# The last feed-forward's rows split by token and turned by DMA, in a gated cross-attention block with routed experts

## The chip, the cores and the metric

One program runs on one core of one Trainium2 chip. The metric is the device time of a run in microseconds (us); a profiled execution adds the span, from the first to the last instruction that the hardware profiler records.

## The reference, cut to what matters

Two layers act on x, 4 sequences of 1024 tokens of width 256. Layer 0 is a cross-attention to 77 context rows and a feed-forward of 8 routed experts plus a shared one. Layer 1 is another cross-attention and a dense feed-forward with integer weights. The change is in that last step:

```
x = x + tanh(g_xattn[0]) * xattn0(layernorm(x), ctx)
x = x + tanh(g_ffn[0])   * moe(layernorm(x))              # 8 experts, top 2, and a shared expert
x = x + tanh(g_xattn[1]) * xattn1(layernorm(x), ctx)
n = layernorm(x)                                          # "n4" in the kernel
h = silu(n @ wg.T) * (n @ wu.T)                           # wg, wu: 768 x 256, integers / 127
x = x + tanh(g_ffn[1])   * (h @ wd.T)                     # wd: 256 x 768
```

## The kernel before, in words

The 4096 tokens are 8 units of 512 (`NG`, 4 tiles of 128 rows, `GT`), two units to a sequence (`GB`). The program is written per engine, each engine's instructions in an order set out by hand, with semaphores between them. Three stages follow one another: layer 0's attention, routing and shared expert (to about 190 us), 40 expert tiles or pairs of tiles (to about 410 us), and layer 1 (the rest). Layer 1 begins with a prologue that also finishes shared-expert work left over (`late_up`, `late_down`), and then runs a loop over the 4 sequences b (`for b in range(B)` in each engine's block). Loop round b does the feed-forward of units 2b (c = 0) and 2b + 1 (c = 1) and, between its parts, the attention and layer norm of the next sequence's units u = 2(b + 1) and u + 1.

The feed-forward of a unit: `up3(b, c, m)` for m = 0 to 5 (L1836) multiplies gate and up weights with the normalized rows in transposed layout, [128 features, 2 halves k, 512 tokens], into PSUM banks 0 to 3. The rows stand as a sum of two fp16 parts, high (`m4Th`) and low (`m4Tl`), so each (gate or up, k) takes two matmuls of 512 columns: 8 matmuls for one m. `silu3` on ScalarE (ACT) reads the gate half, `hidden3` on VectorE (DVE, L2479) multiplies by the up half; up3(m) waits for hidden3(m - 2), whose banks it takes. `high3` (ACT) and `low3` (DVE) split the hidden rows, `down3` multiplies them with the down weights into the same banks 0 to 3, and `final` (DVE, L2493) adds the residual. The next unit's up3(m = 0) waits for the first half of that `final`, and so for its bank.

How a unit's rows come to that layout before the change: `residual3` and `stats4` (DVE), `rstd3` (GpSimd, POOL), `shift3` (DVE), `norm4` (ACT, L1087: 4 tiles, first and second half), which writes the rows by token into the one f32 buffer n4 (the profile drops buffer numbers, so there it is n). `t4(u)` (PE, L1814) turns them by 8 transposes of 128x128 into two PSUM banks; `copy_n4` (ACT, two copies at the helper's line L801) writes the fp16 high parts, `n4_low` (DVE, L2473, two) the low parts, from the banks. norm4(u + 1) waits only for t4(u). In the loop t4(u) stands ahead of `down3(b, 1, ...)` and t4(u + 1) behind it, right ahead of the next round's up3. In the prologue t4(0) stands between two parts of `late_down(2, ...)`, and t4(1) behind up3(0, 0, 0). On DVE the two n4_low of u + 1 and the gathered rows' additions `x2` stand between `final` and the next round's hidden3(b, 0, 0).

The SP queue (`block.sync`) issues plain DMAs: in the loop it stores a unit's output (`store_out`, L535) and, in round 1, loads the last sequence's rows (`load_a(3)`, L531). POOL issues the row gathers (L725), from `paced(2, 0, 3, 1)` on behind a count of hidden3's.

Of the kernel before, what the change touches and what calls it, by code (L numbers as in the profile page):

```python
# [47 lines left out]
def flamingo_kernel(nc, i, out):  # L48
    ctx = ExitStack()
    with ctx:  # L50
# [151 lines left out]
        m4Th = [c2.put(f"m4Th{c}", [P, KD, GT * P], F16) for c in range(GB)]  # L202
        m4Tl = [c2.put(f"m4Tl{c}", [P, KD, GT * P], F16) for c in range(GB)]
# [153 lines left out]
        def _(sp):  # L357
# [174 lines left out]

            def store_out(u):
                sp.wait_ge(sem("out_done"), 2 * (u + 1))
                sp.dma_start(rows(out, u), ost[u % GB]).then_inc(sem(f"out_out{u % GB}"), 16)  # L535
# [263 lines left out]
        def _(act):  # L799
# [317 lines left out]
            def copy_n4(u, ks=range(KD)):  # L1117
                act.wait_ge(sem("t4_done"), u + 1)
                if u >= GB:
                    act.wait_ge(sem("u3_done"), ML * (u - 1))  # L1120
                else:
                    act.wait_ge(sem("u_done"), MS * (NG + u + 2))
                for k in ks:
                    copy(m4Th[u % GB][:, k, :], bank[:, 6 - 2 * (u % GB) + k, :]).then_inc(sem("n4Th_done"), 1)
# [69 lines left out]
            copy_n4(0, (0,))  # L1194
            copy_n4(0, (1,))
            for b in range(B):
# [9 lines left out]
                if b == 0:  # L1206
                    copy_n4(1, (0,))
                high3(b, 0, 0)
                if b == 0:
                    copy_n4(1, (1,))  # L1210
# [46 lines left out]
                if nxt:  # L1257
                    copy_n4(u, (1,))
                if nxt:
                    norm4(u + 1, second)  # L1260
                if nxt:
                    copy_n4(u + 1, (0,))
                if nxt:
                    copy_n4(u + 1, (1,))
# [3 lines left out]
        def _(pe):  # L1268
# [507 lines left out]
            def t3(u, ks=range(KD)):  # L1776
# [3 lines left out]
                if u >= GB:  # L1780
                    pe.wait_ge(sem("n4Tl_done"), KD * GB * (u // GB))
# [26 lines left out]
            def t4(u):  # L1808
                pe.wait_ge(sem("n4_done"), GT * (u + 1))
                pe.wait_ge(sem("x3_done"), u + 1)  # L1810
                base = 6 - 2 * (u % GB)
                for k in range(KD):
                    for j in range(GT):
                        last = pe.transpose(bank[:, base + k, j * P:(j + 1) * P], n4[:, j, k * P:(k + 1) * P], ident)  # L1814
                last.then_inc(sem("t4_done"), 1)

            def up3(b, c, m):
                n = (b * GB + c) * ML + m
                if m < 2:
# [4 lines left out]
                    if m == 0:  # L1824
                        pe.wait_ge(sem("n4Th_done"), KD * (b * GB + c + 1))
# [6 lines left out]
                for q, w, k in order:  # L1832
                    if m == 0 and (q, w, k) == (1, 0, 0):
                        pe.wait_ge(sem("n4Tl_done"), KD * (b * GB + c + 1))
                    wt, part = (wgv, wuv)[w], (m4Th, m4Tl)[q]
                    last = mm(bank[:, 2 * (m % 2) + w, :], wt[:, k, m * P:(m + 1) * P], part[c][:, k, :],  # L1836
# [47 lines left out]
            t4(0)  # L1884
            late_down(2, 2, MS, range(2, GT))
            pe.wait_ge(sem("wint_in"), 48)
            for b in range(B):
# [3 lines left out]
                if b == 0:  # L1891
                    t4(1)
# [29 lines left out]
                if nxt:  # L1922
                    t4(u)
                down3(b, 1, False)
                down3(b, 1, True)
                if nxt:
                    t4(u + 1)
# [3 lines left out]
        def _(dve):  # L1931
# [537 lines left out]
            def n4_low(u, ks=range(KD)):  # L2469
                base = 6 - 2 * (u % GB)  # L2470
                for k in ks:
                    dve.wait_ge(sem("n4Th_done"), KD * u + k + 1)
                    tt(m4Tl[u % GB][:, k, :], bank[:, base + k, :], m4Th[u % GB][:, k, :], ALU.subtract)\  # L2473
# [275 lines left out]
```

## Time and profile before

| what | us |
|---|---|
| median of 3 runs (619.47 to 626.06) | 625.56 |
| the profiled execution: device time | 625.49 |
| its span | 623.7 |
| TensorE matmuls (PE) busy | 580.5 |
| VectorE (DVE) busy | 451.6 |
| ScalarE (ACT) busy | 382.7 |
| loop over sequences: first up3 starts | 449.5 |
| its rounds 1, 2 and 3 start | 497.46, 543.13, 587.61 |

The busy times are shares of work, not of the path: a matmul's record is longer than the time until the next can start (fp16 matmuls of 512 columns are recorded with 0.38 us and start 0.22 us apart). The chain that ended last passes through PE for 61% and DVE for 15% of the span.

### The profile page before, as it was taken

To read this page: it belongs to the slowest core of one execution; us is meant where nothing else is said; L and a number is where in the kernel's file an instruction comes from. 1 tells how busy PE (TensorE), PEld (TensorE's weight loads), DVE (VectorE), ACT (ScalarE), POOL (GpSimd) and SP (SyncE) were. 2 spreads that over 40 slices of the span, in tenths; PEclk is the share of its full clock that TensorE was granted. 3 is DMA by queue.
4 is the path that set the end of the run, shared out by engine and by line. 5 is a ranking of instruction groups with operands and counts; after the bars stand their busy time and mean duration, and the time that the engine had idled before them with its cause. 6 is when DMAs were issued, how large, how long until landed. Compare 5 with 4: busy or idle time off the path is not lost.

```text
span 623.7 us, 12672 instructions
## 1 busy us (share of the span) xinstructions
PE 580.5 (93%) x3830; PEld 462.6 (74%) x3830; DVE 451.6 (72%) x1236; ACT 382.7 (61%) x738; POOL 254.3 (41%) x284
## 2 busy tenths in 40 slices
PE   8899999997976999999999999789898989999997
PEld 7677887875755999999999997676645646655654
DVE  3888878775644777788788873386878798877755
ACT  5677778864623777777677763055584675674743
POOL 4345655453460034563343336657733640500000
PEclk9899999998998899999999999999999999999999
DMA  6334544352135866978979737552212241100000
GB/s 210 97 111 162 202 164 172 135 174 90 63 132 196 309 211 231 320 223 265 310 245 281 239 108 261 174 185 60 68 43 68 69 144 42 68 2 35 35 35 34
DMA packets 46322, 93.14 MB, mean 149 GB/s; under 512 B 7004, under 2 KB 16295, under 8 KB 45999
## 3 DMA queue, kind: packets, MB, share of 16 engines
q1 hardware_dynamic: 38185, 74.34, 34.9%
q0 software_dynamic: 7344, 17.97, 9.7%
q8 instruction: 32, 0.52, 0.4%
q14 instruction: 35, 0.29, 0.1%
q10 hardware_dynamic: 726, 0.02, 0.1%
HBM read 61.32 MB, written 32.17 MB: 150 GB/s over the span
## 4 chain that ended last, share of the span: by engine, by line
PE 61%; DVE 15%; issue 8%; ACT 6%; POOL 4%; another core or an unknown queue 4%; DMA 2%; SPq 0%; ACTq 0%; DVEq 0%; POOLq 0%
PE bank L1332 13%; PE bank L1334 12%; PE bank L1333 12%; PE bank L1836 6%; PE bank L1680 2%; PE bank L1857 2%; POOL yr L725 2%; PE bank L1858 2%; DVE st L2407 2%; DVE g3l L2484 2%; PE bank L1318 2%; DVE sl L2479 2%; PE bank L1296 1%; DVE xa L2398 1%
## 5 line engine op out<-in xcount | busy, mean ns | idle before, releaser
L677 POOL TENSOR_TENSOR yg<-yg,b 128x512 f32<-128x512 f32 x31 | 45.6, 1471 | 98.2 <-ACT yg L801 98.2
L628 POOL DMA_INDIRECT rows_by_expert<-n,pos x64 | 63.7, 995 | 53.1 <-DVE pos L2138 36.6
L725 POOL DMA_INDIRECT yr<-expert_out,out_row x64 | 65.6, 1025 | 28.1 <-issue 19.5
L1332 PE MATMUL bank<-xTh,wph 128*128 128x256 f32 x248 | 73.7, 297 | 1.5 <-DVE xTl L2326 0.9
L1836 PE MATMUL bank<-m4Th,wint 128*128 128x512 f16 x192 | 69.0, 380 | 5.4 <-DVE sl L2479 3.3
L1334 PE MATMUL bank<-xTh,wpl 128*128 128x256 f32 x248 | 71.3, 287 | 0.0
L1333 PE MATMUL bank<-xTl,wph 128*128 128x256 f32 x248 | 71.2, 287 | 0.0
L1836 PE MATMUL bank<-m4Tl,wint 128*128 128x512 f16 x192 | 68.8, 379 | 0.0
L2300 DVE TENSOR_TENSOR wpl<-wraw,wph 128x1024 fp32r<-128x1024 f32 x40 | 49.0, 1226 | 14.3 <-ACT wph L801 13.8
L801 ACT ACTIVATE wph<-wraw 128x1024 fp32r<-128x1024 f32 x40 | 42.3, 1058 | 17.7 <-PE bank L1334 10.4
L1332 PEld LDWEIGHTS bank<-xTh,wph 128*128 128x128 f32 x248 | 48.6, 196 | 2.0 <-issue 1.3
L2479 DVE SCALAR_TENSOR_TENSOR sl<-bank,sl 128x512 f32<-128x512 f32 x48 | 33.1, 689 | 22.6 <-ACT sl L1134 22.4
L1333 PEld LDWEIGHTS bank<-xTl,wph 128*128 128x128 f32 x248 | 48.6, 196 | 0.0
L1334 PEld LDWEIGHTS bank<-xTh,wpl 128*128 128x128 f32 x248 | 48.5, 195 | 0.0
L1857 PE MATMUL bank<-wint,g3h 128*128 128x256 f16 x192 | 42.9, 273 | 1.4 <-DVE g3l L2484 0.8
L1134 ACT ACTIVATE sl<-bank 128x512 f32<-128x512 f32 x48 | 28.3, 590 | 25.1 <-PE bank L1836 24.0
L1858 PE MATMUL bank<-wint,g3l 128*128 128x256 f16 x192 | 42.8, 272 | 0.0
L1332 PE MATMUL bank<-w2h,hTh 128*128 x142 | 40.2, 283 | 1.3 <-DVE hTl L2356 1.3
L1087 ACT ACTIVATE n<-xa,nb,rs 128x256 f32<-128x256 f32 x64 | 34.1, 589 | 11.4 <-DVE nb L2424 11.0
L1333 PE MATMUL bank<-w2l,hTh 128*128 x142 | 40.1, 283 | 0.0
L1334 PE MATMUL bank<-w2h,hTl 128*128 x142 | 40.1, 283 | 0.0
L801 ACT ACTIVATE g3h<-sl 128x512 f16<-128x512 f32 x48 | 30.0, 625 | 16.2 <-DVE sl L2479 16.0
(352 smaller groups left out, 1726.4 us busy)
## 6 DMA issues: line engine op xcount, KB each, us to landing
wraw<-in_wexp SPq DMA_DIRECT2D x40, 512.0 KB
xg<-rows_by_expert SPq DMA_DIRECT2D x31, 256.0 KB, 4.0
expert_out<-yg SPq DMA_DIRECT2D x31, 256.0 KB, 2.7
x_shared<-x SPq DMA_DIRECT2D x8, 512.0 KB
xa<-x_shared SPq DMA_DIRECT2D x4, 1024.0 KB
out<-ost SPq DMA_DIRECT2D x8, 512.0 KB, 2.8
xin<-in_x SPq DMA_DIRECT2D x7, 512.0 KB, 3.7
stage<-in_wexp SPq DMA_DIRECT2D x8, 256.0 KB
```

The lines of the kernel that those rows point to most:

```text
L628: pool.indirect_dma_start(out=xs, out_offset=bass.IndirectOffsetOnAxis(ap=pos[p][:, k, j:j + 1], axis=0), in_=n2[p][:, j, :], in_offset=No ...
L677: pool.tensor_tensor(yg[u % 3], yg[u % 3], b2[:, bass.ds(e, 1), :].broadcast_to([P, 2, D]), ALU.add)\
L725: pool.indirect_dma_start(out=yr[:, c, k, j, :], out_offset=None, in_=ys, in_offset=bass.IndirectOffsetOnAxis(ap=out_row[:, b * GB + c, k, ...
L801: return act.activation(dst, src, ACT.Copy)
L1332: mm(o, ah, bh, start=first, stop=False)
L1333: mm(o, ah, bl, start=False, stop=False)
L1334: return mm(o, al, bh, start=False, stop=final)
L1836: last = mm(bank[:, 2 * (m % 2) + w, :], wt[:, k, m * P:(m + 1) * P], part[c][:, k, :], start=(q == 0 and k == 0), stop=(q == 1 and k == K ...
L1857: mm(bank[:, j, 0:D], g3h[:, k, t], wdv[:, k, :], start=(k == 0), stop=False)
L1858: last = mm(bank[:, j, 0:D], g3l[:, k, t], wdv[:, k, :], start=False, stop=(k == ML - 1))
L2300: tt(wpl[u % 2], wraw[u % 3], wph[u % 2], ALU.subtract).then_inc(sem("low_done0"), 1)
L2479: stt(sl3[n % 3], bank[:, 2 * (m % 2) + 1, :], HID_SCALE, sl3[n % 3], ALU.mult, ALU.mult).then_inc(sem("g3_done"), 1)
```

## The change: what it does

`norm4` still writes n4. ACT now makes the high part from n4 in SBUF by token, half a unit at a time (`high_n4(u, h)`, 2 of them), DVE the low part (`n4_low(u, (h,))`), both into a new buffer n4s[u % 2], [128, 4 tiles, high and low, 256]. When a half's low part is there, the SP queue issues two DMA transposes (`turn_rows`), one for each tile: 128 rows x 512 fp16 elements to 4 blocks of [128, 128] in `m4T`. Those are 4 DMAs of 128 KB for a unit, 32 in all. t4, its 64 PE transposes and the PSUM banks' use by them are gone; `t3` waits for `residual3` to have read its banks and no more. norm4(u + 1) now waits for both n4_low of u. up3(b, c, 0) waits for all four DMAs of its unit, where it waited for the high parts and, four matmuls later, for the low. In the loop high_n4(u) stands earlier on ACT than copy_n4(u) did, ahead of and behind high3(b, 1, 4), and the two n4_low(u) earlier on DVE, behind hidden3(b, 1, 4) and behind low3(b, 1, 4), instead of around `final`. SP issues turn_rows(0) and turn_rows(1) behind load_a(2), and in round b those of u and u + 1 between the two store_out.

```diff
-        m4Th = [c2.put(f"m4Th{c}", [P, KD, GT * P], F16) for c in range(GB)]
-        m4Tl = [c2.put(f"m4Tl{c}", [P, KD, GT * P], F16) for c in range(GB)]
+        m4T = [c2.put(f"m4T{c}", [P, 2 * KD, GT * P], F16) for c in range(GB)]
+        n4s = [c2.put(f"n4s{c}", [P, GT, 2, D], F16) for c in range(GB)]
...
+            def turn_rows(u, hs=range(2)):
+
+                if u >= GB:
+                    sp.wait_ge(sem("u3_done"), ML * (u - 1))
+                for h in hs:
+                    sp.wait_ge(sem("n4l_done"), 2 * u + h + 1)
+                    for j in (2 * h, 2 * h + 1):
+                        sp.dma_start_transpose(m4T[u % GB][:, :, j * P:(j + 1) * P],
+                                               n4s[u % GB][:, j, :, :].rearrange("p q d -> p (q d)"))\
+                            .then_inc(sem(f"n4T_in{u % GB}"), 16)
...
             load_a(2)
+            turn_rows(0)
+            turn_rows(1)
             for b in range(B):
                 if b == 1:
                     sp.wait_ge(sem("xa_in1"), 16)
                     load_a(3)
                 store_out(b * GB)
+                if b + 1 < B:
+                    turn_rows(b * GB + 2)
+                    turn_rows(b * GB + 3)
                 store_out(b * GB + 1)
...
             def norm4(u, tiles=range(GT)):
                 if u:
-                    act.wait_ge(sem("t4_done"), u)
+                    act.wait_ge(sem("n4l_done"), 2 * u)
...
+            def high_n4(u, h):
+
+                act.wait_ge(sem("n4_done"), GT * u + 2 * h + 2)
+                if u >= GB:
+                    act.wait_ge(sem(f"n4T_in{u % GB}"), 64 * (u // GB))
+                copy(n4s[u % GB][:, 2 * h:2 * h + 2, 0, :], n4[:, 2 * h:2 * h + 2, :]).then_inc(sem("n4h_done"), 1)
...
                 silu3(b, 1, 4)
+                if nxt:
+                    high_n4(u, 0)
                 high3(b, 1, 4)
+                if nxt:
+                    high_n4(u, 1)
                 silu3(b, 1, 5)
-                if nxt:
-                    copy_n4(u, (0,))
                 high3(b, 1, 5)
                 if nxt:
                     norm4(u + 1, first)
-                if nxt:
-                    copy_n4(u, (1,))
                 if nxt:
                     norm4(u + 1, second)
...
-            def t4(u):
...
                     if m == 0:
-                        pe.wait_ge(sem("n4Th_done"), KD * (b * GB + c + 1))
+                        pe.wait_ge(sem(f"n4T_in{c}"), 64 * (b + 1))
...
+            def n4_low(u, hs=range(2)):
+                for h in hs:
+                    j = slice(2 * h, 2 * h + 2)
+                    dve.wait_ge(sem("n4h_done"), 2 * u + h + 1)
+                    if u >= GB:
+                        dve.wait_ge(sem(f"n4T_in{u % GB}"), 64 * (u // GB))
+                    tt(n4s[u % GB][:, j, 1, :], n4[:, j, :], n4s[u % GB][:, j, 0, :], ALU.subtract).then_inc(sem("n4l_done"), 1)
...
                 hidden3(b, 1, 4)
+                if nxt:
+                    n4_low(u, (0,))
                 hidden3(b, 1, 5)
                 low3(b, 1, 4)
                 if nxt:
+                    n4_low(u, (1,))
+                if nxt:
                     shift3(1, u + 1)
                 low3(b, 1, 5)
                 if nxt:
                     x3_read(u + 1)
-                if nxt:
-                    n4_low(u, (0,))
                 final(b * GB + 1, (0,))
-                if nxt:
-                    n4_low(u, (1,))
                 final(b * GB + 1, (1,))
```

## Rows read from the trace of the kernel before

**Rows 1.** The page, part 1: busy us, share of the span, instructions of each engine.
```profile
PE 580.5 (93%) x3830; PEld 462.6 (74%) x3830; DVE 451.6 (72%) x1236; ACT 382.7 (61%) x738; POOL 254.3 (41%) x284
```

**Rows 2.** The chain that ended last, in layer 1: start us, us, what.
```profile
462.78 2.81 DMA yr<-expert_out,out_row
...
587.77 10.37 PE bank L1836 x48
```

**Rows 3.** Timeline, prologue into round 0: start us, us, engine, line, op, out<-in, xcount, idle before.
```profile
445.01 2.08 ACT L1087 ACTIVATE n<-xa,nb,rs 128x256 f32<-128x256 f32 x4 [3.24 <-DVE nb L2424]
...
447.14 1.09 PE L1814 MATMUL bank<-ident,n 128*128 128x128 f32 x8 [0.77 <-ACT n L1087]
...
448.90 1.29 DVE L2473 TENSOR_TENSOR m4Tl<-bank,m4Th 128x512 f16<-128x512 f32 x2 [0.37 <-ACT m4Th L801]
...
449.50 1.03 PE L1836 MATMUL bank<-m4Th,wint 128*128 128x512 f16 x4
...
454.40 0.69 DVE L2473 TENSOR_TENSOR m4Tl<-bank,m4Th 128x512 f16<-128x512 f32 x1 [0.77 <-ACT m4Th L801]
...
457.19 0.68 DVE L2479 SCALAR_TENSOR_TENSOR sl<-bank,sl 128x512 f32<-128x512 f32 x1
```

**Rows 4.** Timeline, end of round 1 and start of round 2.
```profile
536.13 0.69 DVE L2479 SCALAR_TENSOR_TENSOR sl<-bank,sl 128x512 f32<-128x512 f32 x1
...
538.01 0.69 DVE L2479 SCALAR_TENSOR_TENSOR sl<-bank,sl 128x512 f32<-128x512 f32 x1 [1.18 <-ACT sl L1134]
...
541.67 0.75 DVE L2493 SCALAR_TENSOR_TENSOR ost<-bank,fgain,xa 128x512 f32<-128x512 f32 x1 [0.99 <-PE bank L1858]
542.26 1.04 PE L1814 MATMUL bank<-ident,n 128*128 128x128 f32 x8
...
543.13 1.03 PE L1836 MATMUL bank<-m4Th,wint 128*128 128x512 f16 x4
...
546.83 0.68 DVE L2479 SCALAR_TENSOR_TENSOR sl<-bank,sl 128x512 f32<-128x512 f32 x1
```

**Rows 5.** Timeline, end of round 0 and start of round 1.
```profile
492.33 0.69 DVE L2479 SCALAR_TENSOR_TENSOR sl<-bank,sl 128x512 f32<-128x512 f32 x1 [1.18 <-ACT sl L1134]
...
497.46 1.03 PE L1836 MATMUL bank<-m4Th,wint 128*128 128x512 f16 x4
...
502.18 0.68 DVE L2479 SCALAR_TENSOR_TENSOR sl<-bank,sl 128x512 f32<-128x512 f32 x1
```

**Rows 6.** Timeline, end of round 2 and start of round 3.
```profile
586.15 0.75 DVE L2493 SCALAR_TENSOR_TENSOR ost<-bank,fgain,xa 128x512 f32<-128x512 f32 x1 [0.99 <-PE bank L1858]
...
587.61 1.03 PE L1836 MATMUL bank<-m4Th,wint 128*128 128x512 f16 x4
```

**Rows 7.** Line L801 on ACT and L2484 on DVE: ns min/median/max, first and last start.
```profile
L801 ACT ACTIVATE g3h<-sl x48: 612/626/631, 454.3 to 616.0; 128x512 f16<-128x512 f32 x48
L2484 DVE TENSOR_TENSOR g3l<-sl,g3h x48: 658/682/694, 459.4 to 616.7; 128x512 f16<-128x512 f32 x48
```

**Rows 8.** The page, part 3 (packets, MB, share of 16 engines) and part 6 (issue to landing).
```profile
q1 hardware_dynamic: 38185, 74.34, 34.9%
...
expert_out<-yg SPq DMA_DIRECT2D x31, 256.0 KB, 2.7
```

**Rows 9.** Timeline: a row gather of 128 KB; the SP queue's load of the last sequence.
```profile
462.78 0.95 POOL L725 DMA_INDIRECT yr<-expert_out,out_row  x1 [0.30 <-issue]
...
499.82 0.38 SPq L531 DMA_DIRECT2D xa<-x_shared  x1
...
510.18 0.88 DVE L2398 SCALAR_TENSOR_TENSOR xa<-yr,gate_all,xa 128x256 f32<-128x256 f32 x2
```

**Rows 10.** Stages: length, busy us (count) of PE, PEld, DVE, ACT, POOL, granted clock, DMA share, GB/s.
```profile
146.00:150.00 4.00, 0.74 (x4) 0.38 (x3) 0.75 (x1) 1.74 (x3) 0.96 (x1) 1.00 0.18 66
150.00:152.00 2.00, 2.00 (x9) 1.60 (x7) 0.88 (x2) 0.64 (x2) 0.00 (x0) 0.64 0.03 8
152.00:154.00 2.00, 2.00 (x7) 0.56 (x5) 1.41 (x4) 0.00 (x0) 0.00 (x0) 0.50 0.01 4
```

More of the change, by code:

```diff
@@ L1115, in softmax3 @@
                                    accum_out=ssum2[:, c:c + 1]).then_inc(sem("attn_done"), 1)
-            def copy_n4(u, ks=range(KD)):
-                act.wait_ge(sem("t4_done"), u + 1)
+            def high_n4(u, h):
+                act.wait_ge(sem("n4_done"), GT * u + 2 * h + 2)
                 if u >= GB:
[L1120 to L1124, printed above, removed]
+                    act.wait_ge(sem(f"n4T_in{u % GB}"), 64 * (u // GB))
+                copy(n4s[u % GB][:, 2 * h:2 * h + 2, 0, :], n4[:, 2 * h:2 * h + 2, :]).then_inc(sem("n4h_done"), 1)
             def silu3(b, c, m):
@@ L1193, in _ @@
             norm4(0, second)
-            copy_n4(0, (0,))
-            copy_n4(0, (1,))
+            high_n4(0, 0)
+            high_n4(0, 1)
             for b in range(B):
@@ L1206, in _ @@
                 if b == 0:
-                    copy_n4(1, (0,))
+                    high_n4(1, 0)
                 high3(b, 0, 0)
                 if b == 0:
-                    copy_n4(1, (1,))
+                    high_n4(1, 1)
                 silu3(b, 0, 1)
@@ L1257, in _ @@
                 if nxt:
-                    copy_n4(u, (1,))
-                if nxt:
                     norm4(u + 1, second)
                 if nxt:
-                    copy_n4(u + 1, (0,))
+                    high_n4(u + 1, 0)
                 if nxt:
-                    copy_n4(u + 1, (1,))
+                    high_n4(u + 1, 1)
         @block.tensor
@@ L1780, in t3 @@
                 if u >= GB:
-                    pe.wait_ge(sem("n4Tl_done"), KD * GB * (u // GB))
+                    pe.wait_ge(sem("x3_done"), GB * (u // GB))
                 for k in ks:
@@ L1806, in out3 @@
                            start=True, stop=True).then_inc(sem("o_done"), 1)
-            def t4(u):
[L1809 to L1815, printed above, removed]
             def up3(b, c, m):
@@ L1832, in up3 @@
                 for q, w, k in order:
[L1833 to L1836, printed above, removed]
+                    wt = (wgv, wuv)[w]
+                    last = mm(bank[:, 2 * (m % 2) + w, :], wt[:, k, m * P:(m + 1) * P], m4T[c][:, KD * q + k, :],
                               start=(q == 0 and k == 0), stop=(q == 1 and k == KD - 1))
@@ L1883, in _ @@
             late_down(2, 2, MS, range(2))
-            t4(0)
             late_down(2, 2, MS, range(2, GT))
@@ L1890, in _ @@
                 up3(b, 0, 0)
-                if b == 0:
-                    t4(1)
                 up3(b, 0, 1)
@@ L1921, in _ @@
                 up3(b, 1, 5)
-                if nxt:
-                    t4(u)
                 down3(b, 1, False)
                 down3(b, 1, True)
-                if nxt:
-                    t4(u + 1)
         @block.vector
@@ L2467, in x3_read @@
                 dve.wait_ge(sem("x3_half"), 2 * u + 2).then_inc(sem("x3_done"), 1)
[L2469 to L2473, printed above, removed]
-                        .then_inc(sem("n4Tl_done"), 1)
+            def n4_low(u, hs=range(2)):
[5 more added lines that the diff above has]
+                    tt(n4s[u % GB][:, j, 1, :], n4[:, j, :], n4s[u % GB][:, j, 0, :], ALU.subtract).then_inc(sem("n4l_done"), 1)
             def hidden3(b, c, m):
@@ L2678, in _ @@
                     x3_read(u + 1)
-                if nxt:
-                    n4_low(u, (0,))
                 final(b * GB + 1, (0,))
-                if nxt:
-                    n4_low(u, (1,))
                 final(b * GB + 1, (1,))
```

## The prediction

> **What bounds the kernel now.** I read the page first: PE is busy for 93% of the span [rows 1], so PE's order is the thread to follow. A busy share says nothing of whether an instruction lies on the path, so next came the chain of waits in layer 1, and then the timeline wherever the changed instructions stand: once in the prologue, and three times where one round of the loop meets the next.
>
> In round 0 the chain does not follow PE. It goes over a gather whose rows land at 462.78 + 2.81 = 465.6 us [rows 2], issued by POOL behind its variance of unit 3. That hangs on DVE's order: in it, after unit 0's first hidden product, come the low parts of unit 1 (454.40), the x2 of unit 3 and the second hidden product (457.19) without a gap, and then unit 3's statistics [rows 3]. So whatever delays unit 0's first up3 delays all of round 0. Where round 1 meets round 2, PE is the thread up to up3's start at 543.13, then DVE up to the hidden product at 546.83 [rows 4]. The meeting of rounds 0 and 1 has the same order, with 4.72 instead of 3.70 us from up3 to that product [rows 4, 5]. Behind round 2 there are no x2, and PE sets the pace from 587.61 on, with 48 matmuls of up3 in 10.37 us, 0.216 each [rows 2, 6].
>
> **PE loses 8 x 8 transposes.** One t4 holds PE for 0.87 us (542.26 to 543.13, [rows 4]), 7.0 us over 8 units. Not much of that is path. t4(u) at the end of a round runs while down3 waits for the hidden product of 536.13 to 536.82 [rows 4], so three of them are worth 0. t4(u + 1) runs while `final` frees the bank: it ends at 541.67 + 0.75 = 542.42, so up3 could start some 0.7 us sooner [rows 4]. t4(1) in the prologue and t4(0) are counted below.
>
> **ACT and DVE.** Work is the same in amount: an f16 copy out of SBUF takes 0.63 us and a subtraction 0.68 [rows 7], against 1.29 for two subtractions out of the bank [rows 3]; started back to back they are 0.60 apart. But their place changes. high_n4(u, 0) falls into ACT's wait for the product at 536.13 and costs nothing. high_n4(u, 1) stands ahead of silu3(b, 1, 5), so the product at 538.01 comes 0.5 later, and with it the second half of down3 and `final`, which then ends at 542.9: of the 0.7 above, 0.2 is left. norm4(u + 1) now waits for the second n4_low(u), since they share n4; DVE gets to it by 540.4 (538.01 + 0.5, then the product, low3(4) and itself: 2.4 after the old 538.01). With 2.1 for norm4 [rows 3] and 0.6 for a copy, unit u + 1's high part is there at 543.1, when `final` is done, so DVE does not stand for it: the next round's first hidden product may come 0.3 sooner in round 2. In round 1 I take 1.1 (that 0.3, and 0.8 of the 1.0 by which 4.72 exceeds 3.70, as wait for t4's copies), in round 3 0.2.
>
> **The wait that is new: the DMAs.** up3(b, c, 0) waits for four transposes. The trace has none, so I set two numbers. From the issue of one to its landing I take 2.7 us, the landing of 256 KB from SBUF [rows 8]. For the distance s between one and the next: at the least, 0.33 us or so, a plain DMA's issue on SP (0.38, [rows 9], is the nearest). At the most, 2.9: a DMA writes 4 x 128 runs of 256 B, 32 for each of 16 engines, and a packet of the SP queue took 0.349 x 623.7 x 16 / 38185 = 0.091 us on average, though for 1.9 KB [rows 8]. I take 1.25 us, the distance between two gathers of 128 rows and 128 KB (0.95 + 0.30, [rows 9]), the row nearest in size and number of rows. A DMA rate for transposes of 261 GB/s stands in the Trainium skill, page DMA: Bandwidth & Descriptors, Latency and other measured facts; by it 128 KB would take an estimated 0.5 us, and the sum would come to about +1.2.
>
> **The prologue.** norm4(0) ends at 447.1 [rows 3], the two copies at 448.3; DVE is free for n4_low(0, 0) at 448.53 (448.90 less the wait of 0.37, [rows 3]), so the halves are ready at 449.2 and 449.8. Four DMAs in a row land at 449.2 + 2.7 + 3s = 455.65. Nothing covers this: PE has the rest of late_down, which moves up by the missing t4(0), and then stands for over 6 us. After landing, 8 matmuls, the silu and the product take 3.1 us, and the low part of unit 1 starts at 458.75 instead of 454.40 (where t4(1) cost 0.77 of waiting, [rows 3]): +4.35. A pause has a second price. After 4 us in which PE was busy for 0.74, the granted clock was 0.64 and then 0.50, that is 1.2 of 2.4 GHz, for 2 us each [rows 10]; 2 x 0.36 + 2 x 0.50 = 1.7 us of work. Sum +6.05. Ends: s = 0.33 lands at 452.8 and gives +1.5 without the clock; s = 2.9 lands at 460.6 and gives +11.0.
>
> **The three meetings of rounds.** The second half is ready at 540.4, so the last DMA lands at 540.4 + 2.7 + s = 544.35 in round 2; by the same offset from the products at 492.33 and, 44.5 later than 538.01, 582.5, at 498.7 and 588.85 [rows 4, 5]. up3 may start without loss until its product would be late: 543.8 (546.83 - 0.3 + 0.7, less 3.46 for 16 matmuls of 0.216), 498.3 by the same rule in round 1, and 587.4 in round 3, where `final` sets it (586.15 + 0.5 + 0.75, [rows 6]). With the gains: round 1 +0.4 - 1.1 = -0.7, round 2 +0.55 - 0.3 = +0.25, round 3 +1.45 - 0.2 = +1.25. Sum +0.8; -1.1 for s = 0.33; for s = 2.9, where the first pair (ready 0.6 before the old product) holds up the second, +3.7, +4.7 and +5.7 = +14.1.
>
> **SP's queue.** turn_rows(3) stands ahead of store_out(1) and load_a(3). The load was issued at 499.82 and is used at 510.18 [rows 9]; it goes out at about 503 instead. 1 MB at the queue's rate (74.34 MB in 34.9% of the span, 341 GB/s, [rows 8]) and 2.3 to land need 5.4 us: 508.4, in time. Cost 0; if SP were held for the whole of each DMA at s = 2.9, about 5. The units u + 1 have some 20 us until their up3: 0.
>
> **Sum.** +6.05 + 0.8 = +6.85 on the profiled execution's 625.49 us (span 623.7, 1.8 around it), 0.07 below the median: 632.3 us.
>
> **Rivals.** *Quick landing, no change:* the DMAs follow each other within about 0.9 us. The plain issue of 0.38 and the small amount of data speak for it [rows 9], the many short runs against. At s = 0.33: +1.5 - 1.1 = +0.4, 625.9 us; below s = 1.15 the loss stays under 1%.
>
> *The transposes were path:* all 7.0 us of t4 come back, and the 0.8 of its copies, against 1.5 in the prologue: 619.2. The rows of t4(u), which ran inside another wait, speak against it [rows 4]. It needs s under 0.5.
>
> *Serial, slow transposes:* s = 2.9, the engines working through short runs at the mean packet's time: +11.0 + 14.1 = +25.1, 650.6 us. It decides from s = 2 on, where the first pair holds up the second (+8.3 + 6.0, 639.8). For a transpose of 128x128 by DMA the Trainium skill, page VectorE: DVE Perf Modes, The three transpose paths, lists 1309 ns; four in a DMA, one after the other, would be an estimated 5.2 us for s and +53, 679 us, the far end of this rival. No row here shows such a transpose.
>
> *It doesn't do what it says:* the transposes turn into element-wise copies, far over 650 us; it is counted with the serial case.
>
> **Numbers.** Forecast (s from 0.9 to 2, 630 to 640 us): 0.45. Quick landing: 0.35. Transposes were path: 0.07. Serial: 0.13. About 1% (6.3 us) is what a measurement of this kernel can tell from no change. Of the forecast's 0.45, 0.09 lies below s = 1.15. Slower: 0.36 + 0.13 = 0.49; within 1%: 0.35 + 0.09 = 0.44; faster: 0.07. The range, 621 to 645, leaves out the path case and most of the serial one; the likeliest case's own is 630 to 640.
>
> **What would show it.** PE's gap before the first up3 on m4T: 6 to 8 us, first start near 455.7; under 4 and the prologue step is wrong. The granted clock in the 4 us behind it at 0.5. The releaser of the first up3 of rounds 1 to 3: DMA, not `final`, and the latter's start 0.5 later than now against the round's product. DMA issue to landing 2.7 for the first of four, s between them. Unit 1's low parts without a wait. It would be wrong if s is under 0.9 or over 2, if the clock stays at 1.0 through the gap, or if the first transpose costs a set-up of its own.

## The result and the profile after

The changed kernel takes 639.81 us, median of 10 runs (637.65 to 644.11), against 626.14 us for the kernel before, median of 10 runs beside it (619.47 to 629.37): 1.023 times as long, 95% interval 1.019 to 1.027. The forecast was 632.3: the sign was right, the loss was 13.7 us where +6.85 was forecast. That 639.81 still lies within 621 to 645 is luck: that width stood for a distance between the DMAs of up to 2 us, and the distance turned out as assumed; other things made the kernel later.

Where does it come in? I took one mark of the timeline that is the same instruction in every kernel of this case, the start of norm4(0), ScalarE's first row of [rows 3], and read from it the first up3 of each round and the end of the span. Ahead of that mark all kernels here issue the same instructions.

| kernel (us behind the start of norm4(0)) | norm4(0) at | first up3 of round 0 | round 1 | round 2 | round 3 | end |
|---|---|---|---|---|---|---|
| before | 445.01 | 4.49 | 52.45 | 98.12 | 142.60 | 178.69 |
| after, less before | 448.71 | +6.29 | +11.31 | +12.43 | +12.21 | +12.27 |

So the part that was changed accounts for 12.27 us: over half arises in the prologue and 5.0 between the first up3 of rounds 0 and 1. The other 3.70 us between the two profiled spans lie ahead of the mark. In the 17 traces of this case norm4(0) starts anywhere from 440.96 to 450.53, with no relation to what was changed behind it, so I take these 3.70 for the spread of single executions; that is argued from the spread, not shown by an experiment. All the comparisons of traces below are made from the mark on.

From the page of the changed kernel: the span; busy us, share, instructions; queue; the group of up3's matmuls with mean ns and the idle time ahead of them.

```profile
span 639.7 us, 12582 instructions
...
PE 579.2 (91%) x3766; PEld 456.1 (71%) x3766; DVE 452.0 (71%) x1236; ACT 384.0 (60%) x738; POOL 253.4 (40%) x284
...
q1 hardware_dynamic: 55593, 78.54, 37.9%
...
L1839 PE MATMUL bank<-m4T,wint 128*128 128x512 f16 x384 | 91.1, 393 | 18.1 <-DMA m4T<-n4s 15.2
```

TensorE issues the 64 transposes less ([rows 1] has 3830) and is busy for nearly as long, since some of its matmuls run at half clock. The SP queue moves 4.2 MB more in 17,408 packets more than in [rows 8], 544 for each of the 32 DMAs. And there is an idle time that did not exist: 15.2 us in which PE waits for transposed rows.

Where those are, in PE's timeline (start us, us, what, in brackets the idle time before and what ended it):

```profile
459.49 7.22 PE L1839 MATMUL bank<-m4T,wint 128*128 128x512 f16 x24 [8.00 <-DMA m4T<-n4s]
...
512.47 8.03 PE L1839 MATMUL bank<-m4T,wint 128*128 128x512 f16 x24 [4.49 <-DMA m4T<-n4s]
...
559.26 5.34 PE L1839 MATMUL bank<-m4T,wint 128*128 128x512 f16 x24 [1.37 <-DMA m4T<-n4s]
...
603.52 6.64 PE L1839 MATMUL bank<-m4T,wint 128*128 128x512 f16 x30 [1.36 <-DMA m4T<-n4s]
```

Four waits, one for each round, and two of them have a sequel: 24 matmuls that take 5.34 us behind a pause of 1.37 took 7.22 and 8.03 behind the long ones. The granted clock says why. Stretches of the changed kernel: length, busy us (count) of PE, PEld, DVE, ACT, POOL, granted clock, DMA share, GB/s.

```profile
452.00:456.00 4.00, 0.00 (x0) 0.00 (x0) 3.75 (x10) 2.07 (x4) 3.29 (x3) 1.00 0.41 101
456.00:460.00 4.00, 0.51 (x2) 0.27 (x3) 0.00 (x0) 0.00 (x0) 0.00 (x0) 0.56 0.49 112
460.00:464.00 4.00, 4.00 (x13) 1.41 (x12) 0.27 (x1) 0.90 (x2) 0.00 (x0) 0.58 0.02 4
...
514.00:518.00 4.00, 4.00 (x11) 1.36 (x10) 1.53 (x5) 1.92 (x4) 0.33 (x1) 0.51 0.49 98
```

The chain that ended last names the same places (start us, us, what):

```profile
505.49 1.19 SPq L540
506.72 5.62 DMA m4T<-n4s
512.47 3.59 PE bank L1839 x8
...
555.40 1.19 SPq L540
556.63 2.50 DMA m4T<-n4s
559.26 1.90 PE bank L1839 x8
...
599.66 1.19 SPq L540
600.89 2.49 DMA m4T<-n4s
603.52 10.53 PE bank L1839 x48
```

The same DMA, with the same 128 KB, is 2.50 us on its way in rounds 2 and 3 and 5.62 us ahead of round 1. That row was the first thing to explain.

### The profile page after: what moved, and what is told of

It is laid out like the page before. It is cut to its first block, busy times and chain, and to the rows that moved or that the text cites. A ratio compares the mean times of both kernels' runs of the same rounds, so it can differ in the third digit from the quotient of the medians.

```text
span 639.7 us, 12582 instructions
## 1 busy us (share of the span) xinstructions
PE 579.2 (91%) x3766; PEld 456.1 (71%) x3766; DVE 452.0 (71%) x1236; ACT 384.0 (60%) x738; POOL 253.4 (40%) x284
## 4 chain that ended last, share of the span: by engine, by line
PE 56%; DVE 15%; issue 9%; ACT 6%; DMA 5%; POOL 5%; another core or an unknown queue 2%; SPq 1%; ACTq 0%; DVEq 0%; POOLq 0%
PE bank L1346 12%; PE bank L1348 12%; PE bank L1347 12%; PE bank L1839 6%; POOL yr L741 2%; DVE g3l L2481 2%; DVE st L2403 2%; PE bank L1694 2%; DVE sl L2476 2%; PE bank L1332 2%; DMA m4T<-n4s 2%; DMA wraw<-in_wexp 2%; PE bank L1310 1%; PE bank L1860 1%
## 5 line engine op out<-in xcount | busy, mean ns | idle before, releaser
L1839 PE MATMUL bank<-m4T,wint 128*128 128x512 f16 x384 | 91.1, 393 | 18.1 <-DMA m4T<-n4s 15.2
L1839 PEld LDWEIGHTS bank<-m4T,wint 128*128 128x128 f16 x384 | 37.4, 100 | 66.3 <-issue 19.0
L693 POOL TENSOR_TENSOR yg<-yg,b 128x512 f32<-128x512 f32 x31 | 44.3, 1430 | 97.9 <-ACT yg L817 97.9
L751 POOL TENSOR_SCALAR ve<-mv 128x4 f32<-128x4 f32 x16 | 5.7, 355 | 90.8 <-DVE mv L2407 85.5
```

The source lines that it names most:

```text
L693: pool.tensor_tensor(yg[u % 3], yg[u % 3], b2[:, bass.ds(e, 1), :].broadcast_to([P, 2, D]), ALU.add)\
```

## The experiments

**One place at a time.** TensorE's transposes were put back for some of the units, and the DMAs kept for the others.

```diff
             def turn_rows(u, hs=range(2)):
+                if not by_dma(u):        # BY_DMA = units 0, 1 | 2 to 7 | 3, 5, 7
+                    return
...
+            def t4(u):                   # as in the kernel before, with copy_n4 and n4_low from the bank
+                if by_dma(u):
+                    return
```

*Units 0 and 1 by DMA*, the prologue. 

> Units 0 and 1 by DMA, units 2 to 7 through PE as before: the prologue's price alone. Theory: +7 us on the kernel before, ratio 1.011. Rival (3.7 us are lost ahead of the loop by the new buffers' addresses, not by waits): +11 us, ratio 1.017. If the DMAs in the prologue were hidden after all: ratio 1.00.

Measured: 633.55 us against 625.72, ratio 1.012 (1.009 to 1.015). From the mark: first up3 +6.28, round 1 +6.89, end +6.93. What the prologue loses is never given back.

*Units 2 to 7 by DMA*, the meetings of rounds. 

> Units 0 and 1 go through PE transposes as before, units 2 to 7 by DMA as in the changed kernel. Theory (the prologue's wait for four DMAs, +6.3 us, and the low clock behind it, +0.8, are half of the loss): about 7 us under the changed kernel, 632 us, ratio to before 1.010, and up3's first start 4.5 us behind the first norm4 instead of 10.8. Rival (most of the loss lies elsewhere: at the meetings of rounds, or ahead of layer 1's loop where the profile of the changed kernel was 3.7 us late already): 636 us or more.

Measured: 630.71 us, ratio 1.009 (1.006 to 1.012). Round 1 +2.81, round 2 +3.43, round 3 +3.18, end +3.23. All of it arises where rounds 0 and 1 meet and in round 1; the other two meetings cost nothing.

The two ends, 6.93 and 3.23, add up to 10.16, which is 2.11 less than the changed kernel's 12.27: the parts don't simply add. Ahead of round 1 this version waits 3.08 us and the 24 matmuls behind the wait take 5.34 us, where the changed kernel, with the prologue's delay ahead of it, waits 4.49 and they take 8.03. Why the same meeting costs less here was not looked into. In round 1 it has a wait of its own, which comes back below.

*Units 3, 5 and 7 by DMA*, the second units of each pair, whose rows have most of a round until they are used. 

> Only units 3, 5 and 7 by DMA, whose up3 comes half a round later; the others through PE. Theory (only the waits of up3 cost): no wait is left, three t4 of 0.87 us ahead of a round's first up3 are gone, 0 to 2 us under the kernel before, ratio 0.997 to 1.000. Rival (transposes and gathers share the DMA engines, and that by itself delays round 0's end by 3 us): ratio 1.005.

Measured: 628.82 us, ratio 1.003 (1.001 to 1.006). Round 1 -0.26, then round 1 itself is 1.98 us longer, and rounds 2 and 3 are not. Hidden transposes should cost nothing; the timeline of this kernel (SP queue, then VectorE) shows what waits:

```profile
502.05 5.26 SPq L554 DMA_TRANSPOSE m4T<-n4s  x4
507.35 0.58 SPq L560 DMA_DIRECT2D out<-ost  x1
508.04 0.38 SPq L544 DMA_DIRECT2D xa<-x_shared  x1
...
515.83 0.88 DVE L2452 SCALAR_TENSOR_TENSOR xa<-yr,gate_all,xa 128x256 f32<-128x256 f32 x2 [3.59 <-DMA xa<-x_shared]
```

Four transposes hold SP for 5.26 us. The load of the last sequence, behind them in program order, goes out 8.8 us behind the start of round 1 (499.23) instead of 2.4 [rows 5, 9], and VectorE waits 3.59 us for it.

**The load ahead of the transposes.**

```diff
-                if b == 1:
-                    sp.wait_ge(sem("xa_in1"), 16)
-                    load_a(3)
                 store_out(b * GB)
                 if b + 1 < B:
                     turn_rows(b * GB + 2)
+                    if b == 0:
+                        sp.wait_ge(sem("xa_in1"), 16)
+                        load_a(3)
                     turn_rows(b * GB + 3)
```

With units 3, 5 and 7 by DMA: 

> Units 3, 5 and 7 are turned by DMAs as in odd_by_dma, and the load of the last batch's rows stands ahead of unit 3's four transposing DMAs in the SP queue instead of behind them. Theory A, SP is held 1.27 us for each transposing DMA and so sends that load late: the wait of 3.59 us of VectorE for x_shared's rows in round 1 goes, the load is issued about 5 us earlier after the start of round 1, and the second round gets back about 2 us: round starts 0, -0.3, -0.3 to 0, -0.7 us from before, about 0.7 us faster than before in all (ratio 0.997 to 1.000). Rival B, the load's bytes and the gathers are what is slow there and its place in the queue is nothing: the wait stays near 3.5 us, the ratio 1.003 as in odd_by_dma. Rival C, the load now ahead of the transposes delays their landing: unit 3's product waits instead, same total as odd_by_dma.

Measured: 624.0 us against 626.52, ratio 0.997 (0.994 to 1.001). Round starts -0.28, -0.73, -1.09, end -1.06.

```profile
499.38 0.37 SPq L544 DMA_DIRECT2D xa<-x_shared  x1
499.97 5.34 SPq L554 DMA_TRANSPOSE m4T<-n4s  x4
...
510.07 0.87 DVE L2452 SCALAR_TENSOR_TENSOR xa<-yr,gate_all,xa 128x256 f32<-128x256 f32 x2
```

The wait is gone and 2.44 us with it (+1.38 to -1.06). Theory A held; the transposes landed in time behind the load too.

In the changed kernel: 

> The changed kernel with only the load of the last batch's rows moved ahead of unit 3's transposes in the SP queue. Its lateness was covered by a round that started late, no wait for it shows in the changed kernel. Theory: within 0.7 us of the changed kernel, round starts the same; the pause ahead of round 1 stays. Rival: the load, 1 MB, now shares the engines with the transposes of unit 3 and that unit's product waits, 1 to 3 us more.

Measured: 638.81 us, ratio 1.019 (1.013 to 1.025); end +10.89 instead of +12.27. Round 1 loses 0.31 us in place of 1.12. The end was expected within 0.7 us of the changed kernel's and is 1.38 earlier. That can't be put to the load, though. In the changed kernel it goes out at 517.91, 5.44 us behind the start of round 1, and VectorE's first addition to its rows starts without a wait:

```profile
525.13 0.88 DVE L2394 SCALAR_TENSOR_TENSOR xa<-yr,gate_all,xa 128x256 f32<-128x256 f32 x2
```

What differs is the pause ahead of round 1, 3.92 instead of 4.49 us, and the slow clock behind it: 24 matmuls take 6.91 instead of 8.03 us.

```profile
511.24 6.91 PE L1839 MATMUL bank<-m4T,wint 128*128 128x512 f16 x24 [3.92 <-DMA m4T<-n4s]
```

Whether the load's new place or chance shortened that pause, one trace of each does not tell.

**The slow landing ahead of round 1.** Traffic of the DMA queues in the changed kernel while those transposes were on their way, 506 to 511 us (packets, MB, share of 16 engines):

```profile
q0 software_dynamic: 148, 0.44, 75.7%
q1 hardware_dynamic: 1063, 0.25, 26.7%
...
q0 software_dynamic: 96, 0.26, 19.3%
```

The last line is the gathers' queue from 496 to 501 us, with no transposes beside it. A gather's packet took 0.193 x 5 x 16 / 96 = 0.16 us there and 0.757 x 5 x 16 / 148 = 0.41 us beside transposes. The two shares of that stretch add up to more than 100%, so a packet's time holds waiting for the other queue's. So the 32 gathers of the last two sequences were put down to copies of 16 numbers a row; those rows' results are then not the reference's:

```diff
+                        if b >= 2:
+                            pool.dma_start(yr[:, c, k, j, 0:16], ys[0:P, 0:16]).then_inc(sem(f"gathered{c}"), 16)
+                            continue
                         pool.indirect_dma_start(
```

> The changed kernel with the 16 row gathers of each of the last two batches put down to small copies of 16 numbers a row (the layer's rows for those batches are then not the reference's). Theory A, the gathers that share the DMA engines with unit 2's transposes between 504 and 509 us are what stretched their landing from 2.5 us behind the last issue to 4.4: the pause ahead of round 1 falls from 4.49 to about 2.5 us or less, near the 1.37 us of rounds 2 and 3, so 2 to 3 us less in all (about 637). Rival B, the landing is slow there for a reason of its own (two pairs issued back to back): the pause stays within 0.7 us of 4.49.

Measured: 634.42 us, ratio 1.014 (1.008 to 1.019); the pause ahead of round 1 is 1.37 us, end +6.31: 5.96 us less than the changed kernel. That is twice what was expected, so leaving out gathers might shorten any kernel. The control has the same edit in the kernel before. 

> Control: the kernel before with the same gathers of the last two batches put down to small copies (rows of those batches are not the reference's). Theory A, the gathers only cost where transposes share the engines with them: round starts within 0.5 us of the kernel before, ratio 0.998 to 1.001, so the changed kernel's 6 us without gathers are all contention. Rival B, gathers slow both kernels alike: 2 to 6 us less here too (ratio 0.990 to 0.997), and only the rest is due to the change.

Measured: 622.56 us, ratio 0.993 (0.991 to 0.996), end -2.67. Rival B held in part: 2.67 of the 5.96 us have nothing to do with the change, 3.29 have. At the start of round 1 the same difference is 3.13 us (4.79 less 1.66). The same without leaving anything out:

```diff
+            pool.wait_ge(sem("n4T_in0"), 128)
             paced(3, 0, 1, 11)
```

> The changed kernel with one wait more on GpSimd: the row gathers of 503.8 to 508.8 us (four of the last batch) start only when unit 2's transposes have landed. Nothing is left out. Theory A, the gathers stretch unit 2's landing by sharing the DMA engines: the pause ahead of round 1 falls from 4.49 to about 1.4 us, round 1 starts 3 to 4 us earlier behind round 0, the total is 3 to 4.5 us less than the changed kernel's (ratio 1.016 to 1.019 to before), as long as VectorE does not then wait for these rows in round 1. Rival B, the whole drop of 6 us without gathers came from elsewhere (VectorE's sums, the port, the clock): the pause stays near 4.5 us and the time near 639.

Measured: 636.7 us, ratio 1.018 (1.013 to 1.022). PE, POOL and VectorE in its timeline:

```profile
507.43 5.34 PE L1840 MATMUL bank<-m4T,wint 128*128 128x512 f16 x24 [1.36 <-DMA m4T<-n4s]
...
507.56 1.23 POOL L741 DMA_INDIRECT yr<-expert_out,out_row  x1 [5.84 <-DMA m4T<-n4s]
...
522.18 0.88 DVE L2395 SCALAR_TENSOR_TENSOR xa<-yr,gate_all,xa 128x256 f32<-128x256 f32 x2 [3.07 <-DMA yr<-expert_out,out_row]
```

The pause is 1.36, the clock stays up, round 1 starts at +8.16 instead of +11.31: 3.15 us are what the gathers cost there, now shown two ways (3.15 and 3.13 at the start of round 1, 3.29 at the end). Some is lost again, since VectorE waits 3.07 us for the rows that were held: end +9.94.

The transposes were not all that came late. VectorE's `final` of unit 1, which waits for matmuls and for no transpose, in the changed kernel and then here:

```profile
509.97 1.41 DVE L2490 SCALAR_TENSOR_TENSOR ost<-bank,fgain,xa 128x512 f32<-128x512 f32 x2 [3.84 <-remote]
```

```profile
505.23 1.62 DVE L2491 SCALAR_TENSOR_TENSOR ost<-bank,fgain,xa 128x512 f32<-128x512 f32 x2 [1.01 <-PE bank L1862]
```

"remote" is a releaser that the profile can't name. This wait, too, is 2.8 us longer, though PE's last matmul ahead of it is recorded as ended at 507.98. The landing at 512.47 came last and so decided. But `final` alone would have held up3 until about 510.7 (an estimate: 509.97 and the 0.75 us of its first half). What held `final` stays open. The Trainium skill, page DMA: Bandwidth & Descriptors, Rules for kernel authors, says that a transpose next to ordinary DMAs needs nothing; its section Queues, rings and completion order says that a DMA engine takes turns between its queues, a packet at a time. The trace fits the second (both queues' packets run in the same 5 us, and each takes longer), and the first holds for the data, not for the time: 5.62 instead of 2.50 us.

**The clock.** 30 matmuls of 512 columns into an unused bank, while PE waits for unit 0.

```diff
             pe.wait_ge(sem("wint_in"), 48)
+            pe.wait_ge(sem("x3_done"), GB)
+            for _ in range(30):
+                mm(bank[:, 7, :], wgv[:, 0, 0:P], wgv[:, 0, 0:512], start=True, stop=True)
```

> The changed kernel with 30 extra 512-column matmuls into an unused bank during TensorE's 8.0 us wait for unit 0's transposes (they start when the rows of layer 1 are normalised, 6.5 us at full clock). Theory A, the low clock that falls in behind that idle time (0.5 for 6.8 us, the first 24 matmuls in 7.22 us instead of 5.2) is due to it: these 24 take about 5.3 us, the total is 1.7 to 2 us less than the changed kernel's. Rival B, the clock falls anyway or the extra matmuls hold the first product up: 24 matmuls stay near 7.2 us, the total the same or up to 1 us more.

Measured: 632.66 us against 626.78, ratio 1.0105 (1.004 to 1.017); end +10.31, 1.96 less than the changed kernel.

```profile
454.11 5.34 PE L1839 MATMUL bank<-m4T,wint 128*128 128x512 f16 x24 [1.67 <-DMA m4T<-n4s]
```

Theory A held. The first hidden product starts 13.56 us behind the mark, against 15.02 in the changed kernel (463.73) and 7.93 in the kernel before: of the +7.09 us 1.46 are the clock and 5.63 the wait. (From up3's own start to the product it is 4.24 against 2.55 us, 1.69; in this version up3 starts 0.22 later.)

**What a transposing DMA costs.** Plain copies of the same bytes in the place of the transposes, the rows staying unturned:

```diff
-                        sp.dma_start_transpose(m4T[u % GB][:, :, j * P:(j + 1) * P],
-                                               n4s[u % GB][:, j, :, :].rearrange("p q d -> p (q d)"))\
+                        sp.dma_start(m4T[u % GB][:, :, j * P:(j + 1) * P],
+                                     n4s[u % GB][:, j, :, :].rearrange("p q (k n) -> p (q k) n", k=KD))\
```

> The changed kernel with each DMA transpose replaced by a plain DMA of the same 128 KB in the same runs of 256 B, so the rows reach up3 untransposed. Theory (the transpose's own issue, 1.27 us on SP, sets the distance between DMAs): issue 0.35 us, the first up3 about 3 us sooner in the prologue, 1 to 3 us at the first meeting of rounds, under 1 at the others: about 633 us, ratio 1.011. Rival (the short runs of 256 B set the pace on the DMA engines): same landing times and 640 us.

Measured: 632.59 us, ratio 1.013 (1.009 to 1.017); an issue holds SP for 0.64 us in the median (0.59 to 1.33), first up3 +5.47, end +6.60. The first up3 starts 0.8 us sooner than with transposes, where about 3 were expected from a hold of 0.35. So about half of the loss is not transposing at all but the way over a DMA. The Trainium skill, page Advanced Engine Details and Errata, X-Bar Transpose (TRN2), says that transposing DMAs are as fast as regular ones; here they hold the queue twice as long (1.27 us) and the kernel ends 5.7 us later with them.

The same DMAs cut in two, 128 x 256 each:

```diff
-                        sp.dma_start_transpose(m4T[u % GB][:, :, j * P:(j + 1) * P],
-                                               n4s[u % GB][:, j, :, :].rearrange("p q d -> p (q d)"))\
+                        for q in range(2):
+                            sp.dma_start_transpose(m4T[u % GB][:, KD * q:KD * (q + 1), j * P:(j + 1) * P],
+                                                   n4s[u % GB][:, j, q, :])\
```

> The changed kernel with each transposing DMA of 128 x 512 cut in two of 128 x 256 (64 DMAs instead of 32, the same bytes and packets). Theory A, an issue costs SP by its size (four blocks of 128 x 128 each): an issue takes about 0.65 us, the pitch of a pair is again 1.27 us, the prologue's product starts where it did, the total within 1 us. Rival B, the cost is mostly per DMA: an issue stays near 1.2 us, so unit 0's landing comes 4 x 1.2 = 4.8 us later, round 0's next units too, and the total is 8 to 15 us more. In between, from 0.9 us an issue, some 2 us more in the prologue and 1 to 2 at each meeting of rounds.

Measured: 666.12 us in its one run, end +35.17, which is 22.9 us more than the changed kernel. Rival B held, more strongly than its 8 to 15 us: each of the first three rounds is 6.5 to 8.2 us longer, as 8 DMAs of one unit hold SP for 10 us, and the second half of the work stands behind the first. In the other direction, m4T is laid out by tile, so that one DMA can turn two tiles, or four:

```diff
-                    for j in (2 * h, 2 * h + 1):
-                        sp.dma_start_transpose(m4T[u % GB][:, :, j * P:(j + 1) * P],
-                                               n4s[u % GB][:, j, :, :].rearrange("p q d -> p (q d)"))\
+                    sp.dma_start_transpose(m4T[u % GB][:, 2 * h:2 * h + 2, :, :].rearrange("p j k n -> p (j k) n"),
+                                           n4s[u % GB][:, 2 * h:2 * h + 2, :, :].rearrange("p j q d -> p (j q d)"))\
```

Two DMAs for a unit: 

> The changed kernel with two transposing DMAs of 128 x 1024 for each unit instead of four of 128 x 512 (the transposed tile is laid out by rows' block first, and the matmuls read it in four pieces of 128). Theory A, drawn from the cut in two: a transposing DMA holds SP about 1.25 us whatever its size, so unit 0 lands some 1.3 us earlier (its second half is ready 1.3 us behind the first, so one issue less is left behind it) to 2.6 us, and the last half of the second unit of each meeting of rounds 1.3 us earlier: ratio to before 1.010 to 1.017. Rival B, the 1.25 us is the work of 512 columns and the cut in two met a floor: an issue takes about 2.5 us, and the total stays within 1 us of the changed kernel's. Matmuls that read in pieces of 128 columns could each cost more than 218 ns: 2 to 4 us more in all would show in their mean.

Measured: 631.37 us against 624.77, ratio 1.010 (1.006 to 1.015), end +6.42.

One DMA for a unit: 

> The same with one transposing DMA of 128 x 2048 for each unit, issued when the second half is split (8 DMAs in all instead of 32). Theory A (a fixed hold per DMA): an issue of about 1.3 us, the second half's readiness sets its start, so the product of each unit starts as in the two-DMA version, or 0.7 to 1.3 us later since all 256-byte packets of the unit (2048 of 0.02 us over 16 engines, 2.6 us) then come behind the second half: ratio to before 1.010 to 1.020. Rival B (cost by size): an issue of 5 us, everything 1 to 4 us later than in the changed kernel at every meeting.

Measured: 634.37 us, ratio 1.015 (1.009 to 1.022), end +11.33. Each issue on SP (ns min/median/max, first and last start), for 512 columns (the changed kernel), 256, 1024 and 2048:

```profile
L540 SPq DMA_TRANSPOSE m4T<-n4s x32: 1188/1267/1336, 452.9 to 607.5; - x32
```

```profile
L541 SPq DMA_TRANSPOSE m4T<-n4s x64: 1168/1247/1722, 454.7 to 633.5; - x64
```

```profile
L539 SPq DMA_TRANSPOSE m4T<-n4s x16: 1232/1237/1379, 445.1 to 592.1; - x16
...
DMA to landing us min/median/max: 3.1/3.2/4.8
```

```profile
L541 SPq DMA_TRANSPOSE m4T<-n4s x8: 1785/1910/1982, 445.8 to 595.0; - x8
...
DMA to landing us min/median/max: 4.3/4.4/5.4
```

A transpose holds the queue for 1.24 to 1.27 us (medians) from 256 to 1024 columns, and 1.91 at 2048. The way to its landing grows with size: 2.5 in the chain at 512 columns (2.63 to PE's start), 3.2, 4.4. Theory A held for the hold up to 1024 columns, not for 2048, where 1.3 was expected; and unit 0's first up3 starts 0.84 us sooner with two DMAs, where 1.3 to 2.6 were. Two DMAs of 1024 are the best of the four sizes by the traces (+6.42; one DMA +11.33, four +12.27; the intervals of the ratios of two and one overlap), and PE reads the tiled layout at no price that shows (388 ns a matmul against 393). They take back half of the loss and still lose 1%.

**Is there a version that beats both?** *Units 5 and 7 alone by DMA*, which meet no prologue, gather or load. 

> Only units 5 and 7 (second tiles of the rounds' pairs, transposed while the next round's first product runs) are turned by DMAs; all else as in the kernel before. Theory A: neither prologue, gathers nor the load meets them, so each of the two rounds is 0.3 to 0.4 us shorter, as round 2 of odd_by_dma was, since TensorE loses 0.87 us of transposes and VectorE and ScalarE read no bank: total -0.7, ratio 0.998 to 1.000. Rival: also a transposing DMA that lands with time to spare costs something in the round, ratio 1.002 or more.

Measured: 623.68 us against 626.52, ratio 0.9964 (0.9932 to 0.9996); rounds -0.07, -0.73, -1.10, end -1.07.

*Units 3, 5 and 7 in DMAs of 1024 columns, with the load ahead.* 

> Units 3, 5 and 7 turned by two DMAs of 128 x 1024 each, the last batch's load ahead of them; units 0, 1, 2, 4, 6 by TensorE. Theory: as in odd_load_first (0.9974), with SP held 2.5 instead of 5.1 us a unit, which nothing waits for any more: ratio 0.995 to 0.999. Rival: TensorE's matmuls and the copies out of the bank over pieces of 128 columns cost more: 0.3 to 1 us a round, ratio 1.000 to 1.004.

Measured: 625.08 us against 626.04, ratio 0.998 (0.995 to 1.001), end -1.11. The traces of the three hidden versions agree on 1.1 us. As a measured time that is at the edge of what can be told: one interval just excludes 1, two do not.

## Why the prediction was wrong, step by step

- **The distance and the landing: right.** s = 1.25 was forecast, and SP's issues of a pair or of four in a row start 1.23 to 1.38 us apart. From the last one's issue PE waits 2.63 us, where 2.7 was taken from [rows 8]; from the second half's readiness (555.37) to up3 (559.26) it is 3.89, forecast 2.7 + s = 3.95. That 1.25 came out is luck in its reason: it was read from row gathers that GpSimd issues, for their like size and number of rows, and the hold of a transpose hardly depends on its size. The rival of serial transposes fell with this: four blocks in one DMA cost no more than two. The Trainium skill, page VectorE: DVE Perf Modes, The three transpose paths, gives 1309 ns for one block of 128x128; the runs show about that figure as the hold of the queue by a whole DMA of two, four or eight blocks, so it must not be multiplied by their number.
- **The prologue: right in kind, 0.9 us short.** The first up3 was to start 6.15 us later (455.65 for 449.50) and started 6.29 later; the gap was 8.00, the far end of the 6 to 8 named; the clock fell as said, for 1.46 us on the path where 1.7 was taken. The short term is the +4.35: unit 1's low part was to follow the first product without a wait, since the 0.77 us of [rows 3] were put to t4(1), which is gone. It waited 0.81. On ScalarE its copy stands behind unit 0's first silu and two tiles of the next unit's first layer norm, with t4 or without. The loss is 6.93 where +6.05 was forecast, and all of it stayed: nothing in round 0 covered any part, as the prediction had read from [rows 2, 3].

```profile
463.10 0.60 ACT L1148 ACTIVATE sl<-bank 128x512 f32<-128x512 f32 x1 [7.42 <-PE bank L1839]
463.59 1.08 ACT L1103 ACTIVATE n<-xa,nb,rs 128x256 f32<-128x256 f32 x2
463.73 0.69 DVE L2476 SCALAR_TENSOR_TENSOR sl<-bank,sl 128x512 f32<-128x512 f32 x1 [7.97 <-ACT sl L1148]
464.57 0.62 ACT L817 ACTIVATE n4s<-n 128x512 f16<-128x512 f32 x1
...
465.23 0.69 DVE L2471 TENSOR_TENSOR n4s<-n,n4s 128x512 f16<-128x512 f32 x1 [0.81 <-ACT n4s L817]
```

- **The meeting of rounds 0 and 1: this step failed.** Forecast was a last landing at 498.7, 1.24 us behind up3's old start of 497.46; measured is a start 4.42 later (11.31 less the prologue's 6.89). The landing of 2.7 us was carried from a quiet stretch to one where gathers of 128 KB were being issued every 1.3 us. The prediction read such rows as a measure for s and never asked what they do to the DMA engines at the same moment. That is 3.15 us; with the gathers held the start is +1.27, as forecast.
- **The clock fell a second time: the prediction had no term for it.** Behind the pause of 4.49 us the granted clock was 0.51 (514 to 518). From up3 to the first product it is 4.24 us in the changed kernel and 2.55 with the gathers held, 1.7 us.
- **The gain behind up3's start: right in kind, too small.** The first product was to come 1.1 us sooner in round 1 and 0.3 in round 2. At full clock it comes 2.55 us behind up3 where it came 4.72 behind [rows 5], and in round 2 of the changed kernel 2.56 where it was 3.70 [rows 4]: 2.2 and 1.1 us sooner. In the changed kernel the slow clock took most of the first back, and round 1 is 1.12 us longer than before; in the version with two DMAs for a unit it is 1.90 shorter (43.77 for 45.67).

```profile
516.71 0.69 DVE L2476 SCALAR_TENSOR_TENSOR sl<-bank,sl 128x512 f32<-128x512 f32 x1 [2.47 <-ACT sl L1148]
...
561.82 0.69 DVE L2476 SCALAR_TENSOR_TENSOR sl<-bank,sl 128x512 f32<-128x512 f32 x1 [0.20 <-ACT sl L1148]
```

```profile
509.98 0.69 DVE L2477 SCALAR_TENSOR_TENSOR sl<-bank,sl 128x512 f32<-128x512 f32 x1 [0.27 <-ACT sl L1149]
```

- **SP's queue: cost 0 came true for another reason.** The load was to go out at about 503, 5.5 us behind the start of round 1, and went out 5.44 behind it. But the check "508.4, in time" took 5.4 us to land and the old use at 510.18, 12.7 behind the start. As the first product comes sooner, so does the use. In the version with units 2 to 7 by DMA (clock up), the load goes out 5.31 us behind the start, VectorE asks for its rows 10.3 behind it, and they come 8.1 us behind the issue, so it waits 3.11:

```profile
507.63 0.38 SPq L544 DMA_DIRECT2D xa<-x_shared  x1
...
515.74 0.88 DVE L2452 SCALAR_TENSOR_TENSOR xa<-yr,gate_all,xa 128x256 f32<-128x256 f32 x2 [3.11 <-DMA xa<-x_shared]
```

  In the changed kernel the slow clock delayed the use and hid this. That is also why mending one of the two (the gathers, the pause, the clock) gives back less than it cost.
- **The other two meetings** were to cost +0.25 and +1.25. With the load out of the way (after_load_first) rounds 1 and 2 are 0.31 longer and 0.22 shorter. From the product before the last one of a round to the next up3 it is indeed 1.17 us more in round 2 (595.35 to 603.52, against 580.61 to 587.61), near the +1.45 read from [rows 6]. What pays for it is that round 2 is 1.4 us shorter up to that product, 1.1 of them at its first product (the gain above), where 0.2 was taken.

The sum, from the starts: 6.89 up to the prologue's end, 4.42 to the start of round 1, 1.12 in round 1, -0.22 in round 2 and +0.06 behind that. Of the 5.4 us that the forecast lacked (12.27 against 6.85) the prologue holds 0.9 and the gathers 3.15. The other 1.4 us are a remainder in which the second fall of the clock (+1.7) stands and the larger gains against it; no experiment separates these. Part of the 13.7 us between the medians, 1.4, is in no stretch that the change touched.

## What to carry to other kernels

A transfer's latency read in a quiet stretch holds for a quiet stretch: before a DMA is put on the path, look which other queue moves data at that moment, and what stands behind it on its own queue for the whole of its issue. A DMA that replaces an on-chip step pays where its result is due a round later (here 1.1 us gained, in the traces), not where the next instruction waits for it. And when a change makes a consumer earlier, check again every transfer that was in time for the old one. If an issue has a fixed price, cut the transfer into as few as the readiness of the data allows, not fewer: two DMAs for a unit beat four and one.

## What the runs showed of the hardware

- The hold of SP's queue by a transposing DMA hardly depends on its size up to 128 x 1024 fp16 (1.24 to 1.27 us), against 0.64 us for plain DMAs of the same 128 KB from SBUF to SBUF and 0.38 for the plain 1 MB load [rows 9].
- Beside transposes, packets of row gathers took 0.41 us on average instead of 0.16, and the transposes' landing 5.62 instead of 2.50 us; VectorE's wait for matmuls in that stretch was 2.8 us longer too. Which of the shared parts of the way they meet in stays open; issuing the transposes from a second queue was not tried.
- The 32 gathers of the last two sequences cost the kernel before 2.67 us too, though no transpose is near them. What they delay there was not looked into.
